# A depthwise convolution whose output stores move from the sync engine's queue to ScalarE's

## The chip, the cores and the metric

The kernel runs on one core of a Trainium2 chip. The metric is the device time of one execution in microseconds. Three runs of the kernel before took 786.66, 788.27 and 788.38 us; the median is 788.27 us. The profile is of another execution, which took 785.76 us, with a span of 784.0 us from its first to its last instruction.

## The reference

The input `x` has 32 images of 384 channels of 56 x 56 points, in float32. Each channel is convolved with its own 3 x 3 filter, with a border of one zero. Ahead of that, `x` is rounded down to a fixed-point grid and clipped, and each weight is rounded to a power of two with its sign:

```python
def round_to_fixed(x):
    q = jnp.clip(jnp.floor(x / delta) * delta, -bound, bound - 1)   # delta = 2**-16, bound = 2**15
    return x + jax.lax.stop_gradient(q - x)
def round_power_of_2(w):
    shift = jnp.round(jnp.log2(jnp.abs(w) + jnp.float32(1e-45)))
    shift = jnp.clip(shift, SHIFT_MIN, 0.0)                          # SHIFT_MIN = -14
    return w + jax.lax.stop_gradient(jnp.sign(w) * jnp.exp2(shift) - w)
out = jax.lax.conv_general_dilated(round_to_fixed(x), round_power_of_2(weight), window_strides=(1, 1),
    padding=((1, 1), (1, 1)), feature_group_count=C, dimension_numbers=('NCHW', 'OIHW', 'NCHW'))
```

## The kernel before

The images of a channel are laid end to end in one line, each row with one zero behind it, and the line is cut into blocks of 128 points. A block lies across the 128 partitions, so a 3 x 3 filter becomes a banded matrix over the points of a block and its neighbour, and the convolution becomes matrix products. A tile is three channels: 2444 columns in (`TIN`), 2442 out (`TOUT`), float32, 128 partitions. So a tile's load moves 128 x 2444 x 4 bytes = 1.251 MB and its store 1.250 MB, 2.50 MB together. There are 128 tiles. The host lays out the input and reads back the output in this form, so that each transfer is 128 rows of 9.8 KB.

A tile passes through these steps, each on one engine, in buffers used in turn (8 for `xb`, 4 each for `hi` and `lo`, 5 for `ob`):

- The sync engine loads `xb` (L106).
- `shift` scales it and moves it by a quarter of the grid. VectorE does this for four tiles of five (L219), ScalarE for each fifth, tiles 4, 9, 14 and so on (L134).
- VectorE's `high_part` clips it into `hi` in float16 (L230), and `rest` writes what is left back to `xb` (L237).
- ScalarE's `low_part` makes the low float16 part `lo` (L142), and VectorE's `clip_low` clips that (L244).
- TensorE's `convolve` multiplies both parts with the tile's bands and sums them in PSUM, in two halves (L289).
- ScalarE's `evict` copies each half from PSUM to `ob` (L150), and the sync engine stores `ob` (L111).

The bands of the tiles to come are built beside this, one batch a tile: TensorE multiplies (`build_bands`, L273), ScalarE copies them out (`evict_bands`, L157). VectorE rounds the weights of the first 48 channels at the start and the others after tile 7.

No planner sets the order. Each engine's list of work is written out by hand, and semaphores connect the lists. An engine takes its list strictly in turn, so an instruction that waits holds all those behind it.

The sync engine sends out eight loads without a wait. Then, in step t, it waits until `low_part(t)` is done, which frees the buffer, and issues the load of tile t + 8; then it waits until both halves of tile t - 2 are evicted and issues that tile's store. All loads and stores are thus in one DMA queue, in this order. At the very end it waits for all stores.

ScalarE's list for tile t is: `low_part(t)`; `shift(t + 2)` where it falls to ScalarE; the second half of tile t - 2, `evict(t - 2, 1)`; one batch of `evict_bands`; the first half of tile t - 1, `evict(t - 1, 0)`. The first half of a tile waits until the store of five tiles earlier has landed, since that store reads the same `ob` buffer (L148). ScalarE's queue issues two small transfers at the start, `spread` and `ones`, and none after that.

Of the kernel before, what the change touches and what calls it, by code (L numbers as in the profile page):

```python
# [8 lines left out]
P = 128  # L9
# [9 lines left out]
TILES = C // CH  # L19
# [10 lines left out]
BUILD_K = JOIN * TAPS  # L30
ONES = 2 * P + P
XB, HB, LB, OB = 8, 4, 4, 5
BEHIND = 2
EVERY, AT = 5, 4
assert JOIN * GROUP <= 512 // (PRODUCTS // 2)

# [13 lines left out]
def conv_kernel(nc, x_dram, w_dram, ones_dram, spread_dram, out_dram):  # L50
# [4 lines left out]
    with ctx:  # L55
        def sb(name, shape, dt):
            return ctx.enter_context(nc.sbuf_tensor(name, shape, dt))

        def sem(name):
            return ctx.enter_context(nc.semaphore(name))  # L60
# [4 lines left out]
        ob = sb("ob", [P, OB, TOUT], fp32)  # L65
# [15 lines left out]
        stored = [sem(f"stored{i}") for i in range(OB)]  # L81
# [6 lines left out]
        lo_made = sem("lo_made")  # L88
        lo_ready = sem("lo_ready")
        sums_ready = sem("sums_ready")  # L90
        evicted = sem("evicted")
# [5 lines left out]
        def act_shifts(t):  # L97
            return t % EVERY == AT
# [4 lines left out]
        @block.sync  # L103
        def _(sp):
            def load(t):
                sp.dma_start(xb[:, t % XB, :], x_dram[t * P:(t + 1) * P, :]).then_inc(x_in[t % XB], 16)  # L106

            def store(t):

                sp.wait_ge(evicted, (t + 1) * 2)  # L110
                sp.dma_start(out_dram[t * P:(t + 1) * P, :], ob[:, t % OB, :]).then_inc(stored[t % OB], 16)  # L111

            sp.dma_start(w0[:, :], w_dram).then_inc(w_in, 16)
            for t in range(XB):
                load(t)
            for step in range(TILES + BEHIND):
                t = step + XB
                if t < TILES:

                    sp.wait_ge(lo_made, t - XB + 1)  # L120
                    load(t)
                if step >= BEHIND:
                    store(step - BEHIND)

            for s in range(OB):
                sp.wait_ge(stored[s], 16 * len(range(s, TILES, OB)))

        @block.scalar
        def _(act):
            def shift(t):  # L130

                x = xb[:, t % XB, :]
                act.wait_ge(x_in[t % XB], (t // XB + 1) * 16)
                nc.scalar.activation(x, x, ACT.Copy, scale=UNIT, bias=-QUARTER).then_inc(act_shifted, 1)  # L134

            def low_part(t):

                act.wait_ge(rest_ready, t + 1)
                if t >= LB:

                    act.wait_ge(sums_ready, (t + 1 - LB) * 2)
                nc.scalar.activation(lo[:, t % LB, :], xb[:, t % XB, :], ACT.Copy,  # L142
                                     scale=-BELOW_ONE, bias=-TO_HALF_GRID).then_inc(lo_made, 1)

            def evict(t, h):
                if h == 0 and t >= OB:

                    act.wait_ge(stored[t % OB], t // OB * 16)  # L148
                act.wait_ge(sums_ready, t * 2 + h + 1)
                nc.scalar.activation(  # L150
                    ob[:, t % OB, :].rearrange("p (c n) -> p c n", c=CH)[:, :, h * HALF:(h + 1) * HALF],
                    sums[:, h, :, 0:HALF], ACT.Copy).then_inc(evicted, 1)

            def evict_bands(group, i):

                act.wait_ge(band_sums, group * STEP + i + 1)
                nc.scalar.activation(  # L157
                    bands[:, group % 2, :, i * BATCH:(i + 1) * BATCH].rearrange("p c (n j) -> p c n j", n=PRODUCTS),
                    band_ps[:, :, 0:JOIN * GROUP].rearrange("p n (j c) -> p c n j", c=GROUP),
                    ACT.Copy).then_inc(bands_ready, 1)  # L160


            act.dma_start(spread[:, :], spread_dram).then_inc(spread_in, 16)  # L163
            act.dma_start(ones[:, :], ones_dram).then_inc(ones_in, 16)
            for i in range(STEP):
                evict_bands(0, i)
            for t in range(TILES):
                low_part(t)
                if t + 2 < TILES and act_shifts(t + 2):
                    shift(t + 2)  # L170
                if t > 1:
                    evict(t - 2, 1)
                if t > 0:
                    if t - 1 + STEP < TILES:
                        evict_bands((t - 1) // STEP + 1, (t - 1) % STEP)
                    evict(t - 1, 0)
            evict(TILES - 2, 1)
            evict(TILES - 1, 0)
            evict(TILES - 1, 1)

        @block.vector
        def _(dve):
# [166 lines left out]
```

## Time and profile before

| | before |
|---|---|
| median of three runs | 788.27 us |
| profiled execution | 785.76 us |
| its span | 784.0 us |
| VectorE (DVE) busy | 746.5 us, 95% |
| ScalarE (ACT) busy | 704.5 us, 90% |
| TensorE (PE) busy | 619.9 us, 79% |
| mean granted clock of TensorE | 0.978 |
| DMA queue of the sync engine | 320.34 MB, 98.4% of the engines' span |
| mean DMA rate over the span | 409 GB/s |

Busy time is the union of an engine's instructions; issuing a DMA and waiting do not count. The DMA row says how long the packets of that queue took, as a share of the time of the core's 16 DMA engines. The DMA engines, VectorE and ScalarE are all near full by these shares, so the shares alone don't say which of them sets the time. In the rows further down, a line such as L150 is a line of the kernel, `q` behind an engine's name (SPq, ACTq) is its sequencer, which waits and issues DMAs, and `out<-in` names the buffers.

### The profile page before, as it was taken

How to read it: one execution, taken by the hardware profiler on the slowest of the kernel's cores; microseconds unless marked ns; L12 is line 12 of the kernel's file. 1: busy time of each engine (PE TensorE's matmuls, PEld its weight loads, DVE VectorE, ACT ScalarE, POOL GpSimd, SP SyncE). 2: the span in 40 equal slices, each digit the busy share in tenths (PEclk: the TensorE clock that was granted, in tenths of full speed). 3: DMA queues.
4: the chain of work that ended last, by engine and by line, in shares of the span. 5: the costliest groups of instructions: out<-in, count | busy, mean ns of one | idle time of the engine just before them, and what ended most of it. 6: DMA issues, size and time to landing. Idle time of an engine off the chain costs nothing.

```text
span 784.0 us, 9036 instructions
## 1 busy us (share of the span) xinstructions
PE 619.9 (79%) x3584; PEld 337.4 (43%) x3584; DVE 746.5 (95%) x523; ACT 704.5 (90%) x538; POOL 0.2 (0%) x4
## 2 busy tenths in 40 slices
PE   3786788788788788788788788798788787798786
PEld 1343444444444444444444444344344344354343
DVE  8899999999999999999999999999999999999992
ACT  3896999999999999999989989889989999899885
POOL 0000000000000000000000000000000000000000
PEclk9998999999999999999999999999999999999999
DMA  9999999999999999999999999999999999999976
GB/s 371 406 380 363 380 413 418 421 425 422 421 423 424 423 422 423 423 424 422 423 423 423 424 423 424 423 422 424 421 424 424 424 423 421 422 424 422 401 297 261
DMA packets 37157, 320.96 MB, mean 409 GB/s; under 512 B 4204, under 2 KB 4348, under 8 KB 4348
## 3 DMA queue, kind: packets, MB, share of 16 engines
q1 hardware_dynamic: 36948, 320.34, 98.4%
q8 instruction: 28, 0.46, 0.2%
q14 instruction: 13, 0.11, 0.0%
q10 hardware_dynamic: 168, 0.06, 0.0%
HBM read 160.34 MB, written 160.04 MB: 409 GB/s over the span
## 4 chain that ended last, share of the span: by engine, by line
DVE 42%; DMA 37%; ACT 9%; issue 9%; PE 2%; ACTq 0%
DMA out_rows<-ob 36%; DVE xb L237 21%; DVE hi L230 11%; DVE xb L219 7%; ACT lo L142 5%; DVE lo L244 3%; ACT ob L150 2%; ACT xb L134 2%; PE sums L289 2%; PE band_ps L273 1%; ACT bands L157 1%; DMA ones<-ones_rows 1%; DVE wd L211 0%; ACTq L163 0%; DVE wp L207 0%
## 5 line engine op out<-in xcount | busy, mean ns | idle before, releaser
L289 PE MATMUL sums<-hi,bands 128*128 128x407 f16 x1536 | 525.3, 342 | 143.6 <-ACT ob L150 73.0
L289 PE MATMUL sums<-lo,bands 128*128 128x407 f16 x1536 | 524.9, 342 | 0.0
L150 ACT ACTIVATE ob<-sums 128x1221 f32<-128x1221 f32 x256 | 306.2, 1198 | 48.1 <-DMA out_rows<-ob 28.0
L237 DVE SCALAR_TENSOR_TENSOR xb<-hi,xb 128x2444 f32<-128x2444 f16 x128 | 345.9, 2702 | 0.0
L142 ACT ACTIVATE lo<-xb 128x2444 f16<-128x2444 f32 x128 | 287.9, 2250 | 13.5 <-DVE xb L237 13.5
L289 PEld LDWEIGHTS sums<-hi,bands 128*128 128x128 f16 x1536 | 151.6, 99 | 299.6 <-ACT ob L150 109.2
L230 DVE TENSOR_SCALAR hi<-xb 128x2444 f16<-128x2444 f32 x128 | 183.4, 1433 | 15.7 <-ACT xb L134 15.7
L289 PEld LDWEIGHTS sums<-lo,bands 128*128 128x128 f16 x1536 | 151.5, 99 | 104.1 <-issue 7.0
L219 DVE TENSOR_SCALAR xb<-xb 128x2444 f32<-128x2444 f32 x103 | 147.5, 1432 | 0.1
L157 ACT ACTIVATE bands<-band_ps 128x768 f16<-128x768 f32 x128 | 105.5, 824 | 11.2 <-PE band_ps L273 11.2
L244 DVE TENSOR_SCALAR lo<-lo 128x2444 f16<-128x2444 f16 x128 | 102.0, 797 | 4.9 <-ACT lo L142 4.9
L273 PE MATMUL band_ps<-wd,ones 72*128 72x192 f16 x512 | 67.1, 255 | 14.3 <-ACT bands L157 7.3
L273 PEld LDWEIGHTS band_ps<-wd,ones 72*128 72x128 f16 x512 | 47.7, 101 | 36.3 <-ACT bands L157 10.2
L134 ACT ACTIVATE xb<-xb 128x2444 f32<-128x2444 f32 x25 | 55.7, 2228 | 0.0
L211 DVE TENSOR_SCALAR wd<-wp,spread 72x48 f16<-72x48 f32 (+1 forms) x16 | 3.8, 312 | 0.1
L194 DVE TENSOR_SCALAR wa<-w 72x48 int32<-72x48 int32 (+1 forms) x2 | 0.5, 255 | 3.1 <-DMA w<-w_rows 3.1
L157 ACT ACT_TABLE_LOAD x1 | 1.3, 1283 | 1.7 <-PEq L338 1.7
L197 DVE SCALAR_TENSOR_TENSOR wg<-wp,wa 72x48 f32<-72x48 f32 (+1 forms) x2 | 0.7, 355 | 0.1
L203 DVE SCALAR_TENSOR_TENSOR wa<-w,wg 72x48 f32<-72x48 f32 (+1 forms) x2 | 0.7, 355 | 0.1
L198 DVE SCALAR_TENSOR_TENSOR wg<-wg,wp 72x48 f32<-72x48 f32 (+1 forms) x2 | 0.7, 354 | 0.1
L206 DVE TENSOR_TENSOR wa<-wg,w 72x48 f32<-72x48 f32 (+1 forms) x2 | 0.7, 354 | 0.1
L204 DVE TENSOR_TENSOR wg<-wa,wp 72x48 f32<-72x48 f32 (+1 forms) x2 | 0.7, 354 | 0.1
(8 smaller groups left out, 2.6 us busy)
## 6 DMA issues: line engine op xcount, KB each, us to landing
xb<-x_rows SPq DMA_DIRECT2D x128, 1222.0 KB, 21.6
out_rows<-ob SPq DMA_DIRECT2D x128, 1221.0 KB, 22.7
w<-w_rows SPq DMA_DIRECT2D x1, 108.0 KB
ones<-ones_rows ACTq DMA_DIRECT2D x1, 54.0 KB
spread<-spread_rows ACTq DMA_DIRECT2D x1, 2.2 KB
```

Of the source, the lines that this page charges most:

```text
L134: nc.scalar.activation(x, x, ACT.Copy, scale=UNIT, bias=-QUARTER).then_inc(act_shifted, 1)
L142: nc.scalar.activation(lo[:, t % LB, :], xb[:, t % XB, :], ACT.Copy, scale=-BELOW_ONE, bias=-TO_HALF_GRID).then_inc(lo_made, 1)
L150: nc.scalar.activation(ob[:, t % OB, :].rearrange("p (c n) -> p c n", c=CH)[:, :, h * HALF:(h + 1) * HALF], sums[:, h, :, 0:HALF], ACT.Cop ...
L157: nc.scalar.activation(bands[:, group % 2, :, i * BATCH:(i + 1) * BATCH].rearrange("p c (n j) -> p c n j", n=PRODUCTS), band_ps[:, :, 0:JO ...
L197: step(nc.vector.scalar_tensor_tensor(g, p, SQRT2_UP, a, ALU.mult, ALU.is_le))
L211: last = nc.vector.tensor_scalar(wd[:, j, some], p, spread[:, j:j + 1], 1 / UNIT, ALU.mult, ALU.mult)
L219: nc.vector.tensor_scalar(x, x, UNIT, QUARTER, ALU.mult, ALU.subtract).then_inc(x_shifted, 1)
L230: nc.vector.tensor_scalar(hi[:, t % HB, :], xb[:, t % XB, :], -HI_LIMIT, HI_LIMIT, ALU.max, ALU.min).then_inc(hi_ready, 1)
L237: nc.vector.scalar_tensor_tensor(x, hi[:, t % HB, :], -TO_HALF_GRID, x, ALU.add, ALU.subtract).then_inc(rest_ready, 1)
L244: nc.vector.tensor_scalar(part, part, LO_LOWEST, LO_HIGHEST, ALU.max, ALU.min).then_inc(lo_ready, 1)
L273: last = nc.tensor.matmul(band_ps[:, n, 0:JOIN * GROUP].rearrange("p (j c) -> p j c", c=GROUP), ones[:, at:at + P], wd[:, :, group * GROUP ...
L289: last = nc.tensor.matmul(sums[:, h, c, 0:HALF], band, parts[k][:, first:first + HALF], start=(side == 0 and k == 0), stop=(side == 1 and ...
```

## The change

The stores leave the sync engine's list and enter ScalarE's. The sync engine is left with the loads, and each load waits for `low_part` of the tile eight before it, as before. On ScalarE the store of tile t - 2 is issued as the last item for tile t, behind `evict(t - 1, 0)`, on ScalarE's own DMA queue. It waits for the same count of evictions as before, which `evict(t - 2, 1)` completes, three items earlier in the list. For the last two tiles the order is `evict(126, 1)`, `evict(127, 0)`, store 126, `evict(127, 1)`, store 127. The number of transfers, their sizes, the buffers and the conditions under which buffers are used again stay as they are.

```diff
--- before.py
+++ after.py
@@ -30,7 +30,6 @@
 BUILD_K = JOIN * TAPS
 ONES = 2 * P + P
 XB, HB, LB, OB = 8, 4, 4, 5
-BEHIND = 2
 EVERY, AT = 5, 4
 assert JOIN * GROUP <= 512 // (PRODUCTS // 2)
 
@@ -105,22 +104,13 @@
             def load(t):
                 sp.dma_start(xb[:, t % XB, :], x_dram[t * P:(t + 1) * P, :]).then_inc(x_in[t % XB], 16)
 
-            def store(t):
-
-                sp.wait_ge(evicted, (t + 1) * 2)
-                sp.dma_start(out_dram[t * P:(t + 1) * P, :], ob[:, t % OB, :]).then_inc(stored[t % OB], 16)
-
             sp.dma_start(w0[:, :], w_dram).then_inc(w_in, 16)
             for t in range(XB):
                 load(t)
-            for step in range(TILES + BEHIND):
-                t = step + XB
-                if t < TILES:
-
-                    sp.wait_ge(lo_made, t - XB + 1)
-                    load(t)
-                if step >= BEHIND:
-                    store(step - BEHIND)
+            for t in range(XB, TILES):
+
+                sp.wait_ge(lo_made, t - XB + 1)
+                load(t)
 
             for s in range(OB):
                 sp.wait_ge(stored[s], 16 * len(range(s, TILES, OB)))
@@ -150,6 +140,11 @@
                 nc.scalar.activation(
                     ob[:, t % OB, :].rearrange("p (c n) -> p c n", c=CH)[:, :, h * HALF:(h + 1) * HALF],
                     sums[:, h, :, 0:HALF], ACT.Copy).then_inc(evicted, 1)
+
+            def store(t):
+
+                act.wait_ge(evicted, (t + 1) * 2)
+                act.dma_start(out_dram[t * P:(t + 1) * P, :], ob[:, t % OB, :]).then_inc(stored[t % OB], 16)
 
             def evict_bands(group, i):
 
@@ -174,9 +169,13 @@
                     if t - 1 + STEP < TILES:
                         evict_bands((t - 1) // STEP + 1, (t - 1) % STEP)
                     evict(t - 1, 0)
+                if t > 1:
+                    store(t - 2)
             evict(TILES - 2, 1)
             evict(TILES - 1, 0)
+            store(TILES - 2)
             evict(TILES - 1, 1)
+            store(TILES - 1)
 
         @block.vector
         def _(dve):
```

## Rows read from the trace of the kernel before

**Rows 1.** Two stretches: busy us of PE, PEld, DVE, ACT, POOL; clock, DMA share, GB/s.
```profile
294.00:392.00 98.00, 79.37 (x476) 43.85 (x474) 98.00 (x66) 94.45 (x73) 0.00 (x0) 1.00 1.01 423
392.00:490.00 98.00, 79.97 (x466) 43.38 (x464) 94.73 (x64) 89.62 (x69) 0.00 (x0) 0.98 1.01 423
```

**Rows 2.** Chain that ended last, early half: start us, us, what.
```profile
152.07 2.71 DVE xb L237
...
180.75 2.71 DVE xb L237
```

**Rows 3.** The chain in the late half.
```profile
414.70 23.49 DMA out_rows<-ob
...
438.22 0.02 ACT ob L150
...
444.77 23.41 DMA out_rows<-ob
...
715.42 23.46 DMA out_rows<-ob
```

**Rows 4.** DMA issues, median us to landing: stores 98:196, 294:392; loads, stores 392:490.
```profile
out_rows<-ob SPq DMA_DIRECT2D x18, 1221.0 KB, 14.0
...
out_rows<-ob SPq DMA_DIRECT2D x17, 1221.0 KB, 22.7
...
xb<-x_rows SPq DMA_DIRECT2D x17, 1222.0 KB, 23.5
out_rows<-ob SPq DMA_DIRECT2D x16, 1221.0 KB, 25.2
```

**Rows 5.** All stores: ns of an issue (min/median/max), first and last start, landing.
```profile
L111 SPq DMA_DIRECT2D out_rows<-ob x128: 332/343/347, 33.9 to 779.1; - x128
...
DMA to landing us min/median/max: 4.3/22.7/26.1
```

**Rows 6.** Stretches 20:60 and 60:100, columns as in rows 1.
```profile
20.00:60.00 40.00, 31.06 (x178) 17.03 (x179) 36.85 (x28) 37.10 (x28) 0.00 (x0) 1.00 1.00 393
60.00:100.00 40.00, 28.10 (x158) 15.12 (x157) 39.72 (x39) 31.91 (x26) 0.00 (x0) 0.91 0.97 372
```

**Rows 7.** Page, part 2: DMA rate in 40 slices of 19.6 us.
```profile
GB/s 371 406 380 363 380 413 418 421 425 422 421 423 424 423 422 423 423 424 422 423 423 423 424 423 424 423 422 424 421 424 424 424 423 421 422 424 422 401 297 261
```

**Rows 8.** All waits of VectorE: us in total, times, longest.
```profile
DVE hi L230 <- ACT xb L134: 15.7, 13, 1.8
DVE lo L244 <- ACT lo L142: 4.9, 2, 2.5
DVE wa L194 <- DMA w<-w_rows: 3.1, 1, 3.1
```

**Rows 9.** Waits of the sync engine's queue: us in total, times, longest.
```profile
SPq L106 <- ACT lo L142: 499.4, 120, 17.6
SPq L111 <- ACT ob L150: 187.4, 128, 7.8
```

**Rows 10.** Timeline of the sync queue and of ScalarE: start us, us, instruction.
```profile
385.04 0.34 SPq L111 DMA_DIRECT2D out_rows<-ob  x1
385.61 1.19 ACT L150 ACTIVATE ob<-sums 128x1221 f32<-128x1221 f32 x1
386.67 2.25 ACT L142 ACTIVATE lo<-xb 128x2444 f16<-128x2444 f32 x1
```

**Rows 11.** Waits of ScalarE in the stretch 100:380.
```profile
ACT lo L142 <- DVE xb L237: 7.1, 20, 0.4
```

**Rows 12.** Timeline of ScalarE at the end: idle us before, and what ended it.
```profile
773.70 1.19 ACT L150 ACTIVATE ob<-sums 128x1221 f32<-128x1221 f32 x1 [1.26 <-PE sums L289]
775.83 1.19 ACT L150 ACTIVATE ob<-sums 128x1221 f32<-128x1221 f32 x1 [0.95 <-PE sums L289]
```

**Rows 13.** All loads: us to landing.
```profile
DMA to landing us min/median/max: 5.6/21.6/24.1
```

**Rows 14.** The chain at the start.
```profile
1.38 5.51 DMA ones<-ones_rows
```

## The prediction, made before the change was run

> **What bounds the kernel now.** I read the stretches first, then the chain, then the transfers' times to landing, then the waits of single engines. The chain has two halves. Up to about 380 us it is VectorE with hardly a gap: VectorE is busy 98.00 of 98.00 us in the stretch 294:392 [rows 1], and the same instruction of five tiles later starts at 180.75 after 152.07, so five tiles take 28.68 us and one 5.74 [rows 2]. After 380 us the chain is a loop through the stores: a store is issued at 414.70, lands 23.49 us later, ScalarE's eviction that reuses its buffer starts at once (438.22), and the store of five tiles on goes out at 444.77 [rows 3]. From 414.70 to 715.42 there are ten such turns, 300.72 us for 50 tiles: 6.01 us a tile.
>
> The reader could take that loop for a latency that a shorter queue would cut. The times to landing say otherwise [rows 4]. While VectorE set the pace, a store's landing grew from 14.0 us (98:196) to 22.7 us (294:392), and stayed near 25 once the loop had closed. Transfers thus came in faster than they were served: in the 196 us between the middles of these stretches 196/5.736 = 34.2 tiles were offered, and serving them took 196 + 8.7 = 204.7 us, 5.99 us for one load and one store together. That agrees with 6.01 of the late half, from other rows. So the DMA engines serve a tile in 6.0 us from early on, VectorE needs 5.74, and the difference piles up in the queue until five output buffers hold no more. The store wait is how the DMA rate reaches ScalarE; it is not a cost of its own. (The page's mean of 423 GB/s would be 2.50 MB / 423 = 5.91 us a tile; a transfer lands with its last part, so the slower figure counts.)
>
> How much could the order of the transfers alone give back? 128 tiles at 6.0 us are 768 us, the first load is issued at 1.2, and an undisturbed store needs 4.3 us where its share of the 6.0 is 3.0 [rows 5]: 768 + 1.2 + 1.3 = 770.5 of 784.0, so 13.5 us are gaps. Of these the stretches 20:60 and 60:100 at 393 and 372 GB/s against 423 make 2.8 + 4.8 us [rows 6], and the first slice at 371 makes 2.4 [rows 7]. VectorE is busy 36.85 and 39.72 of 40 us there, and its whole list of waits has no load of x in it [rows 8]: too little was asked of the DMA engines, and a second queue asks for no more. Some 3.5 us are left for the end. That is the most that a better order can win.
>
> **The change, part by part.**
>
> *Taken from the sync engine:* 128 waits and 128 issues. Its queue stands 499.4 us waiting for ScalarE's low parts [rows 9]; it is never late with a load, and a load's own condition comes later in ScalarE's order than the store's ahead of it. Gain 0. The 187.4 us that it waits for evictions are nobody's loss either.
>
> *Added to ScalarE's queue:* 128 issues of 343 ns [rows 5], 44 us in all, each with a wait on `evicted` for an eviction that stands two instructions earlier, so the wait is over when it is reached. Queued behind it is the next tile's `low_part`, on which VectorE's `clip_low` and TensorE wait. The cover is the eviction just dispatched: it runs 1.19 us from 385.61, and `low_part` starts 386.67, 0.13 us before it ends [rows 10], so the sequencer works ahead of the engine by at least that. If it gets to the issue as the eviction starts, 0.34 lies inside 1.19 and costs 0. No row shows a DMA issue between two activations, so the other bound: ScalarE is busy 94.45 us in a stretch of 98/5.736 = 17.1 tiles [rows 1], 5.53 a tile. All of the issue exposed and one overlap of 0.1 lost make 5.97; with the 7.1 us in 280 that it waits for VectorE anyway [rows 11], 0.15 a tile, 6.12. I take 0, since the one nearest row, the overlap, shows dispatch ahead; the upper end is (6.12 - 6.01) x 125 = +14 us.
>
> The Trainium skill, "TensorE: Matmul & The Clock Gate", section "Architectural detail: the array is 16× 32×32, not 1× 128×128", gives ScalarE an instruction queue eight deep. By it the issue is hidden whole, the 0 that I take; the rows here show only the last 0.1 us of running ahead.
>
> *Stores go out later.* Today one is issued 0.02 us after its eviction; tomorrow behind `evict_bands` and the dispatch of the next eviction, 385.04 against 385.61 plus the sequencer's step, so 0.6 to 0.8 us later [rows 10]. Three places feel it. (a) Early, while the queue is short, half the work comes up to 0.8 us late, once: +0.4. (b) In the loop the 6.6 us between landing and next issue become 7.4, so a store may spend only 22.7 instead of 23.5 in the queue, and the queue holds 0.8 us less. A tile is a load and a store, so ScalarE falls half of that behind: +0.4. (c) At the end store 126 waits for the dispatch of `evict(127, 0)`, 775.83 instead of 774.9 [rows 12]. It needs 4.3 us, to 780.2, beside the last store, issued at 779.1: they share 1.1 us, at half speed each that is at most 0.55, and I take +0.3. Bounds of the three together: 0, if all is hidden, and 0.8 + 0.8 + 1.1 = +2.7.
>
> *Two queues instead of one.* In one queue a store stands behind the loads issued ahead of it. With two, both have work nearly all the time: in the late half a load takes 23.5 us and a store 25.2 [rows 4], about four of each in hand. Served in turn, each queue gets a tile's half per 6.0 us, as now; both grow by the same 0.26 us a tile and the stores fill their buffers at about the same tile. No gain, no loss. Below zero this can go if two queues make the engines quicker; the end of that is VectorE's pace, (30.07 - 28.68) x 11.8 turns from 385 to 739 us = -16.4 us. No steady stretch has two busy queues, so the rate may fall too, and I use the same size as upper end. I take 0.
>
> The rule that speaks against any gain here is the Trainium skill's, "DMA: Bandwidth & Descriptors", section "Issuing engines are not separate DMA queues": DMAs from different engines run on the same 16 engines and interleave, and issuing from several saves only sequencer time. By that rule the sum would be the issue and the delay alone; that both queues together are no quicker is open in the rows.
>
> Sum: 785.76 of the profiled execution + 0 + 0 + 1.1 + 0 = 786.9. The median shown is 788.27, 2.5 above that execution (and the runs lie 1.7 apart), so in its terms 788.27 + 1.1 = 789.4.
>
> **Rivals.**
>
> *A. The engines move more with two queues (faster).* For it: 6.0 us a tile is slower than the 5.91 of the mean rate, so there is some slack inside. Against: the share of the engines' time is 1.01 in every steady stretch [rows 1]. Catching up that 0.09 gives 128 x 0.09 = -11.5, at most -16.4: 771.9 to 786.
>
> *B. Loads win the larger share (slower).* From the point where stores get less than half while loads are in hand, loads land soon (5.6 us is the shortest seen [rows 13]) and stores alone wait. The queue then holds 23.5 - 5.6 = 17.9 us less, ScalarE falls half of it behind, and at the end that work remains when no load is left to go beside it: up to +8.9, 797.2. For it: nothing orders the two queues. Against: the one transfer on ScalarE's queue beside the loads, 54 KB, landed 5.51 us after its issue [rows 14], while the sync engine sent out eight loads without a wait, some 24 us of work at 3.0 each; it was not held until they were done.
>
> *C. The issue is exposed on ScalarE (slower):* up to +14, 802.3, as worked out above. Against: ScalarE idles 8.4 of 98 us in the late half [rows 1].
>
> *D. The change does not separate the stores,* because both queues are drained in the order of issue: 788.3 to 789. The 54 KB transfer speaks neither way on this.
>
> **How the numbers follow.** The forecast has 0.55, with a range of its own of 788 to 791; A 0.23, B 0.12, C 0.07, D 0.03. A measurement of this kernel can tell 0.2% (1.6 us) from no change. Of the forecast 0.40 falls within that, 0.12 above and 0.03 below; of A 0.21 is faster and 0.02 the same; of B 0.11 slower and 0.01 the same; C is slower; D the same. So faster 0.24, same 0.46, slower 0.30. Leaving out a tenth at either end cuts A at about -9 and B and C at about +9: 779 to 797.
>
> **What would show it.** Right: five tiles still take 30.0 us in the late half, a store's landing stays over 20 us there and a load's near it, the rate stays 423 GB/s, and the store's issue comes within 0.2 us of the start of an eviction with `low_part` no later. A: a tile under 5.95 us and the wait of ScalarE for stores gone. B: loads landing in under 10 us, stores still over 20. C: ScalarE's gap ahead of `low_part` grown to 0.3 us, with VectorE waiting for it. The prediction fails outright if the rate with two queues differs from that with one by more than 0.2%.

## The result and the profile after

The changed kernel takes 779.17 us (median of four runs, 778.10 to 781.99), against 788.33 us for the kernel before in the same comparison (786.66 to 789.55). The ratio is 0.9896, with a 95% interval of 0.9877 to 0.9916: 1.0% faster, clear of the 0.2% that can be told apart. The forecast was "the same", 789.4 us, and the range began at 779.0. The profiled execution has a span of 776.8 us, 7.2 less than before; executions of one kernel lay up to 3.9 us apart in this comparison.

The stretches, with the columns of [rows 1] and [rows 6]: busy us of PE, PEld, DVE, ACT and POOL, granted clock, DMA share, GB/s.

```profile
60.00:100.00 40.00, 28.23 (x159) 15.11 (x157) 39.69 (x40) 31.92 (x25) 0.00 (x0) 0.91 0.95 374
...
294.00:392.00 98.00, 79.38 (x476) 43.95 (x474) 98.00 (x66) 94.48 (x72) 0.00 (x0) 1.00 1.01 426
392.00:490.00 98.00, 80.60 (x485) 44.77 (x482) 98.00 (x66) 93.69 (x73) 0.00 (x0) 1.00 1.01 427
```

In steady work the DMA engines move 426 to 427 GB/s where they moved 423. VectorE is busy without a gap in 392:490 too, where it lost 3.3 us before [rows 1]: its own pace lasts some 86 us longer. The early stretch 60:100 has hardly changed from 372 [rows 6].

The chain of waits in the late half; start us, us, what:

```profile
471.50 22.32 DMA out_rows<-ob
500.40 23.20 DMA out_rows<-ob
530.18 23.14 DMA out_rows<-ob
...
708.53 23.09 DMA out_rows<-ob
```

The loop of [rows 3] is still there. It closes at 471 us instead of 385, and a turn takes (708.53 - 500.40)/7 = 29.73 us, 5.95 us a tile, where it took 30.07 and 6.01.

ScalarE waits less for stores (us in total, times, longest):

```profile
ACT ob L140 <- DMA out_rows<-ob: 18.3, 23, 1.5
```

Before:

```profile
ACT ob L150 <- DMA out_rows<-ob: 28.0, 33, 1.6
```

The times to landing in 98:196, 294:392 and 588:686, after [rows 4]:

```profile
out_rows<-ob ACTq DMA_DIRECT2D x18, 1221.0 KB, 11.8
...
out_rows<-ob ACTq DMA_DIRECT2D x17, 1221.0 KB, 18.3
...
out_rows<-ob ACTq DMA_DIRECT2D x17, 1221.0 KB, 23.7
xb<-x_rows SPq DMA_DIRECT2D x16, 1222.0 KB, 24.8
```

A store's landing grows by 6.5 us in 196, where it grew by 8.7. Worked as in the prediction, serving a tile takes 202.5/34.2 = 5.92 us. Loads and stores still share evenly, about four of each in hand.

ScalarE's list around one store (its timeline; start us, us, instruction), after [rows 10]:

```profile
384.27 1.17 ACT L140 ACTIVATE ob<-sums 128x1221 f32<-128x1221 f32 x1
385.34 0.80 ACT L152 ACTIVATE bands<-band_ps 128x768 f16<-128x768 f32 x1
385.47 0.34 ACTq L147 DMA_DIRECT2D out_rows<-ob  x1
386.03 1.19 ACT L140 ACTIVATE ob<-sums 128x1221 f32<-128x1221 f32 x1
387.10 2.24 ACT L132 ACTIVATE lo<-xb 128x2444 f16<-128x2444 f32 x1
...
538.89 1.24 ACT L140 ACTIVATE ob<-sums 128x1221 f32<-128x1221 f32 x1
...
541.47 1.19 ACT L140 ACTIVATE ob<-sums 128x1221 f32<-128x1221 f32 x1 [0.64 <-DMA out_rows<-ob]
541.47 0.34 ACTq L147 DMA_DIRECT2D out_rows<-ob  x1
542.55 2.23 ACT L132 ACTIVATE lo<-xb 128x2444 f16<-128x2444 f32 x1
```

The first store's eviction ends at 385.44 and the store goes out at 385.47. In the list it stands behind the eviction that starts only at 386.03: the sequencer had handed that one over 0.56 us ahead of its start. The second store's eviction ends at 540.13, but the store goes out at 541.47, because the eviction ahead of it in the list first waits for an older store. Over all 128 stores the delay behind the own eviction is 0.62 us in the mean (43% at 0.03, the longest 2.94); before it was 0.02 to 0.03 for every store. In both places `low_part` still starts 0.11 to 0.12 us before the eviction ends, so the issue itself costs ScalarE nothing here.

Where the 7.2 us of the span came from follows from an account in bytes. Both kernels move 320.96 MB. The views of the transfers give what is moved in the first 100 us and in the last 60; the rate between is the rest divided by the time between.

| | MB in the first 100 us | GB/s between | MB in the last 60 us | span, us |
|---|---|---|---|---|
| before | 38.05 | 422.5 | 19.29 | 784.0 |
| after | 38.00 | 426.2 | 20.11 | 776.8 |

The rate accounts for 263.6 MB/422.5 - 263.6 MB/426.2 = 5.4 us, the 0.82 MB more at the end for 1.9 us, and the start for 0.1 us the other way: 7.2. These are single executions. The 1.9 us at the end are not shown to come from the split: the run with one queue on ScalarE, further down, moves the same 20.11 MB there.

### The profile page after: what moved, and what is told of

Same layout as the page of the kernel before. It is cut to its first block, busy times and chain, and to the rows that moved or that the text cites. A ratio compares the mean times of both kernels' runs of the same rounds, so it can differ in the third digit from the quotient of the medians.

```text
span 776.8 us, 9036 instructions
## 1 busy us (share of the span) xinstructions
PE 614.7 (79%) x3584; PEld 336.4 (43%) x3584; DVE 746.3 (96%) x523; ACT 704.6 (91%) x538; POOL 0.2 (0%) x4
## 2 busy tenths in 40 slices
DMA packets 37157, 320.96 MB, mean 413 GB/s; under 512 B 4204, under 2 KB 4348, under 8 KB 4348
## 4 chain that ended last, share of the span: by engine, by line
DVE 53%; DMA 27%; ACT 9%; issue 8%; PE 2%; ACTq 0%
DMA out_rows<-ob 27%; DVE xb L236 26%; DVE hi L229 14%; DVE xb L218 9%; ACT lo L132 4%; DVE lo L243 3%; ACT ob L140 2%; ACT xb L124 2%; PE sums L288 2%; ACT bands L152 1%; PE band_ps L272 1%; DMA ones<-ones_rows 1%; DVE wd L210 0%; ACTq L158 0%; DVE wa L202 0%
## 5 line engine op out<-in xcount | busy, mean ns | idle before, releaser
L243 DVE TENSOR_SCALAR lo<-lo 128x2444 f16<-128x2444 f16 x128 | 100.4, 784 | 5.0 <-ACT lo L132 5.0
```

Of the source, the lines that this page charges most:

```text
L243: nc.vector.tensor_scalar(part, part, LO_LOWEST, LO_HIGHEST, ALU.max, ALU.min).then_inc(lo_ready, 1)
```

## The experiments

The question was what raised the rate. Theory 1: a DMA engine serves a row faster when its two queues hold a load and a store at the same time. Theory 2: any two busy queues do it. Theory 3: it is ScalarE's issue of the stores, or their place. A second question was whether the DMA engines are the bound, as the prediction read it. Each ratio below is to the kernel before as timed beside that run (medians of 786.86 to 787.38 us), so runs are best compared by their ratios.

### Transfers alone

```diff
+    if phase == "E":
+        return [whole(kind, t) for t in range(n) for kind in ("load", "store")], []
+    if phase == "F":
+        return [whole("load", t) for t in range(n)], [whole("store", t) for t in range(n)]
+    if phase == "G":
+        return ([whole(kind, t) for t in range(0, n, 2) for kind in ("load", "store")],
+                [whole(kind, t) for t in range(1, n, 2) for kind in ("load", "store")])
```

The first list is the sync engine's, the second ScalarE's; up to eight transfers of a kind are in flight.

> No computation: only loads and stores of the kernel's size, in nine phases with all transfers awaited between them; the output is constant. A: 24 loads, one queue. B: 24 loads, every other one on ScalarE's queue. C, D: the same for stores. E: load and store in turn, one queue, 24 each. F: loads on the sync engine's queue, stores on ScalarE's. G: load and store in turn on both queues, even tiles on one, odd on the other. H, I: like E and F, but in pieces of 32 partitions. Theory 1 (each DMA engine is quicker when it alternates between a load row and a store row from two queues): E about 24 x 6.0 = 144 us and F about 143 or less, at 423 against 427 GB/s in their middles; B like A and D like C within 0.2%; G between E and F; I quicker than H. Theory 2 (any two busy queues are quicker than one): B quicker than A, D than C, by 0.5 to 1%, and G like F. Theory 3 (the order in the kernel, not the queues): E like F, H like I.

The nine phases A to I in order (start:end length, then DVE, POOL, clock, DMA share, GB/s):

```profile
13.63:86.94 73.31, 0.00 (x0) 0.00 (x0) 1.00 0.98 410
87.08:160.46 73.38, 0.00 (x0) 0.00 (x0) 1.00 0.98 409
160.54:233.72 73.18, 0.00 (x0) 0.00 (x0) 1.00 0.98 410
233.89:307.89 74.00, 0.00 (x0) 0.00 (x0) 1.00 0.97 406
308.03:455.66 147.63, 0.00 (x0) 0.00 (x0) 1.00 0.99 407
455.81:600.87 145.06, 0.00 (x0) 0.00 (x0) 1.00 0.99 414
601.01:749.50 148.49, 0.00 (x0) 0.00 (x0) 1.00 0.99 404
749.64:855.11 105.47, 0.00 (x0) 0.00 (x0) 1.00 0.98 380
855.25:958.21 102.96, 0.00 (x0) 0.00 (x0) 1.00 0.97 389
```

A second queue of the same kind gains nothing: loads 73.38 against 73.31, stores 74.00 against 73.18. Nor do two queues that each hold both kinds in step (G, 148.49 against E's 147.63). Loads on one and stores on the other take 145.06, 1.7% less than E, and in pieces 102.96 against 105.47. Theory 2 falls. So does the stores' place in theory 3, since nothing here waits on an engine; in F the stores are ScalarE's too, so its other half, the issuer, is left to the runs below.

The packet records of the traces say where in a transfer the time goes. A row of 9.8 KB takes 368 ns in nearly every case after the change, and hardly any row is shorter (366 at the least). Rows of exactly 368 ns, in the middle half of a phase or from 100 to 680 us of a kernel:

```
before, one queue           41%, mean 372.6 ns
after                       95%, mean 369.2 ns
transfers alone, A (loads)  46%, mean 370.7 ns
transfers alone, C (stores) 27%, mean 372.6 ns
transfers alone, E          66% of the loads, 63% of the stores, means 376.5 and 374.4 ns
transfers alone, F          100% of the loads, 95% of the stores, means 368.0 and 374.7 ns
transfers alone, G          62% of the loads, 55% of the stores, means 379.1 and 380.4 ns
```

In the kernels the two means differ by 0.9%, as the two rates do (422.5 and 426.2 GB/s). Most of that is a stretch of a few ns: without the rows above 400 ns (0.9% of them before, 0.4% after) the means are 371.3 and 368.4. In E and G, 3 to 9% of the rows are above 400 ns, and these add more there; so do 4% of the stores in this F. The stretch is not there from the start: in A, 98% of the rows begun between 33.6 and 38.6 us take 368 ns, and 6% of those between 53.6 and 58.6. In the pieces of I only 61% of the loads and 55% of the stores take 368 ns, so the pattern is shown for whole tiles.

The next two runs ask whether a queue must hold one kind alone, or whether a load and a store need only stand side by side (J: one queue begins with a store), and whether the roles can be swapped (K).

```diff
+    if phase == "J":
+        return ([whole(kind, t) for t in range(0, n, 2) for kind in ("load", "store")],
+                [whole(kind, t) for t in range(1, n, 2) for kind in ("store", "load")])
+    if phase == "K":
+        return [whole("store", t) for t in range(n)], [whole("load", t) for t in range(n)]
```

> No computation, transfers alone as in the first such run, 24 loads and 24 stores a phase, in the order F E G J K F E J; the output is constant. New: J, both queues with both kinds, but one begins with a load and the other with a store, so that a load and a store stand side by side; K, stores on the sync engine's queue and loads on ScalarE's. Theory 1 (a DMA engine is quicker when its two queues hold a load and a store at the same time): J and K like F, about 145 us; G and E 147.5 to 148.5; F, E and J the same at their second place within 0.3%. Theory 1b (a queue must hold one kind alone): K like F, J like G, 148. Theory 4 (it hangs on the phase's place in the run): the second F, E and J differ from the first.

> Transfers alone again, in the order A J G J G K F J G E; the output is constant. Theory 1 (a load and a store side by side in an engine's two queues): J about 144 us at each place, with G and E at 147.5 to 148.5, K and F 143 to 145. Theory 1b (each queue must hold one kind): J like G, 148, and the 143.9 of its second place before was chance. If J scatters between the two while K and F stay: queues with both kinds are quick only as long as load and store happen to stay side by side, and nothing holds them there.

The phases F E G J K F E J of the first of the two:

```profile
13.63:167.31 153.68, 0.00 (x0) 0.00 (x0) 1.00 0.94 391
167.58:316.09 148.51, 0.00 (x0) 0.00 (x0) 1.00 0.99 404
316.23:464.58 148.35, 0.00 (x0) 0.00 (x0) 1.00 0.99 405
464.73:613.55 148.82, 0.00 (x0) 0.00 (x0) 1.00 0.99 404
613.98:756.87 142.89, 0.00 (x0) 0.00 (x0) 1.00 1.00 420
757.30:900.92 143.62, 0.00 (x0) 0.00 (x0) 1.00 0.99 418
901.06:1048.70 147.64, 0.00 (x0) 0.00 (x0) 1.00 0.99 407
1048.85:1192.79 143.94, 0.00 (x0) 0.00 (x0) 1.00 1.00 417
```

Of the second (A J G J G K F J G E), the phases J, G and K that come second, third and sixth:

```profile
87.01:230.06 143.05, 0.00 (x0) 0.00 (x0) 1.00 1.00 420
230.49:380.54 150.05, 0.00 (x0) 0.00 (x0) 1.00 0.98 400
...
674.04:817.12 143.08, 0.00 (x0) 0.00 (x0) 1.00 1.00 420
```

K took 142.89 and 143.08, F 143.62 and 144.29 behind the first phase, E 147.64 to 148.51, G 148.35 to 150.05. J took 143.05, 143.44, 143.60 and 143.94, and once 148.82, with half of its rows stretched that time. The packet records show what was different. Take the middle half of a phase and look at the rows that begin in each microsecond. In that J over four fifths of them are of one kind in 84% of the microseconds, and in G in 68 to 76%: both queues moved loads, then both stores. In the quick Js this is so in 1 to 17%. So side by side is enough, and theory 1b, one kind to a queue, falls; but J's queues do not always stay side by side.

It is not enough that loads and stores mix over the core as a whole. From 400 to 680 us of the kernel before, loads are 30 to 70% of the rows begun in 90% of the microseconds, and still only 38% of the rows take 368 ns. That leaves the two queues within one DMA engine, as theory 1 has it; the packet records do not name the engine, so this last step is inferred.

Theory 4, that the place in the run counts, is left with one case: the first F, 153.68, the first phase of its run. Its transfers' first parts landed every 5.86 us, the last parts every 6.30 (load to load), so that at the end of the phase the slowest parts were 11 us behind. Why is open.

### One queue again, on ScalarE

```diff
-                sp.wait_ge(lo_made, t - XB + 1)
-                load(t)
+                if t + XB < TILES:
+                    load(t + XB)          # act.wait_ge(lo_made, ...), act.dma_start
                 if t > 1:
                     store(t - 2)
```

> Loads and stores both on ScalarE's queue, the stores issued where the changed kernel issues them, each load just ahead of them. Only the split of the queue is undone. Theories 1 and 2 (two queues make the engines quicker): back to the time of before, 788 us within 0.2%, 6.0 us a tile in the late half, 423 GB/s. Theory 3 (what counts is that ScalarE issues the stores, or their place): 779 us, 426 GB/s.

Measured: 788.67 us, ratio 1.002 (1.0004 to 1.0037) to the kernel before. In the stretch 400:680 it moves 423 GB/s (last column):

```profile
400.00:680.00 280.00, 229.56 (x1306) 123.75 (x1306) 268.48 (x177) 255.43 (x196) 0.00 (x0) 0.96 1.01 423
```

and in its chain five turns of the store loop take 687.19 - 536.52 = 150.67 us:

```profile
536.52 23.75 DMA out_rows<-ob
...
687.19 24.02 DMA out_rows<-ob
```

That is 6.03 us a tile, with ScalarE issuing every store just as in the changed kernel. For the rate, the split of the queue is what counts, not the issuer. That the time also comes out near that of before is a balance: 1.4 MB less than before in the first 100 us, with loads that stand later in ScalarE's list, and 0.8 MB more in the last 60.

### The roles swapped, and the stores on GpSimd

```diff
-                if t > 1:
-                    store(t - 2)
+                if t + XB < TILES:
+                    load(t + XB)          # on ScalarE; the sync engine issues all stores
```

> The loads issued by ScalarE on its queue and the stores by the sync engine. Theory 1 (one kind of transfer to a queue, whoever issues): 779 us within 0.3%, 5.95 us a tile, rows of 368 ns. Theory 3 (the stores' issue by ScalarE): 787 to 788 us. Loads stand one eviction later in ScalarE's list than they could, and the early stretches may show that.

Measured: 779.22 us, ratio 0.9902 (0.9888 to 0.9916), 426.1 GB/s between. Theory 1, as expected, and theory 3 falls: with the stores back on the sync engine, each 0.02 to 0.03 us behind its eviction, the gain is the same.

```diff
+        @block.gpsimd
+        def _(pool):
+            for t in range(TILES):
+                pool.wait_ge(evicted, (t + 1) * 2)
+                pool.dma_start(out_dram[t * P:(t + 1) * P, :], ob[:, t % OB, :]).then_inc(stored[t % OB], 16)
```

> The stores issued by GpSimd, which does nothing else, on its own queue; loads on the sync engine's. Theory 1 (two queues, one of each kind, whoever issues): 779 us within 0.3%, 5.95 us a tile. Theory 3 (ScalarE as the issuer): 787 to 788 us. A third outcome, slower than 788, would mean that GpSimd's way of issuing costs by itself; the trace would then show stores issued late or the rate below 423 GB/s.

Measured: 783.44 us, ratio 0.9956 (0.9942 to 0.9971): neither 779 nor 788. The rate between is the fast one, 426.6 GB/s, with 95% of the rows at 368 ns. What is missing stands at both ends. The stretch 60:100 moves 346 GB/s where the change has 374:

```profile
60.00:100.00 40.00, 27.70 (x153) 14.79 (x154) 39.65 (x40) 31.86 (x25) 6.46 (x5) 0.91 0.90 346
```

and the stores' own line shows one reason (ns of an issue, min/median/max):

```profile
L176 POOL DMA_DIRECT2D out_rows<-ob x128: 531/533/4336, 35.9 to 776.5; - x128
```

An issue takes 0.53 us and up to 4.34, against 0.34 on ScalarE; the longest falls at 81.58 us. 36.55 MB are moved in the first 100 us against 38.00, and 18.92 MB in the last 60 us against 20.11. At 426 GB/s that is 3.4 and 2.8 us, and the span is 5.6 us longer than after the change. How much of it the issues make is not shown: they begin 0.29 us behind the eviction, less than the mean of 0.62 after the change, and the first eviction already starts 1.2 us later (29.04 against 27.81 us), before any store.

### By parity

```diff
+                if t < TILES and t % 2 == 0:        # sync engine: even tiles, loads and stores
+                    load(t)
+                if step >= 2 and step % 2 == 0:
+                    store(step - 2)
...
+                if t > 1 and t % 2 == 1:            # ScalarE: odd tiles, loads and stores
+                    store(t - 2)
```

> Even tiles' loads and stores on the sync engine's queue, odd tiles' on ScalarE's: two queues, but each with both kinds. Theory 2 (two queues): 779 us and 426 GB/s as with the change. Theory 1 (a load row beside a store row): rows meet by chance, so between, about 784 us and 424 to 425 GB/s. Theory 3 (the stores' issue): between as well, since half the stores are issued by ScalarE.

Measured: 783.73 us, ratio 0.9959 (0.9939 to 0.9978), right where theory 1 put it, but not for its reason. The rate between is 425.7 GB/s, nearly that of the change, with 89% of the rows at 368 ns; a turn of the loop takes 29.74 us (566.15 to 595.89):

```profile
566.15 22.36 DMA out_rows<-ob
595.89 23.11 DMA out_rows<-ob
```

Issued one tile apart, a load of one queue may mostly meet a store of the other, as in phase J; the share of rows at 368 ns fits that, but the pairing itself is not shown. The loss is at the ends: 37.05 MB in the first 100 us (2.2 us) and 18.60 in the last 60 (3.5 us). Why the split by parity loses there is open.

### More output buffers

```diff
-XB, HB, LB, OB = 8, 4, 4, 5
+XB, HB, LB, OB = 7, 4, 4, 6
```

> The kernel before, one queue, with six output buffers instead of five and seven input buffers instead of eight. If the DMA engines' 6.0 us a tile is the bound, as the prediction read it: 788 us within 0.2%; VectorE's pace of 5.74 us a tile lasts some 22 tiles longer, until the stores' landing has grown to about 30 us, and the gain is given back at the end, when the queue drains. If the store's landing is a latency that costs by itself: the loop of five tiles in 30.0 us becomes one of six, the waits for stores go, and the time falls to about 772 us (16 us less).

> The changed kernel with six output buffers and seven input buffers. If the DMA engines are the bound after the change too, at 5.95 us a tile: 779 us within 0.2%, with VectorE's pace kept longer, perhaps to the end of the loads. If what is left of the waits for stores costs time by itself (18.3 us of waits): 771 us or less.

Measured: on the kernel before 787.99 us, ratio 1.0003 (0.9991 to 1.0015); on the changed kernel 778.86 us, 0.9895 (0.9879 to 0.9912). Neither moved (the change by itself has 0.9896). In the second, no wait of ScalarE for a store is left; its evictions wait for TensorE alone, and VectorE a little for loads (waits: us in total, times, longest):

```profile
ACT ob L140 <- PE sums L288: 24.0, 39, 2.1
DVE xb L218 <- DMA xb<-x_rows: 5.1, 7, 0.9
```

Waits of 18.3 us disappear and the time stays. That is what it looks like when a wait only passes on the rate of the DMA engines. On one queue the loop sets in later, and 23.1 of the 28.0 us of waits are left. The account in bytes shows a trade: one load less ahead costs at the start (36.53 MB against 38.00), one store more in hand wins at the end (21.49 against 20.11).

### Two additions that follow from the account

```diff
-XB, HB, LB, OB = 8, 4, 4, 5
+XB, HB, LB, OB = 8, 4, 3, 6
```

> The changed kernel with six output buffers and all eight input buffers; the room comes from lo, three buffers instead of four. By the account in bytes (bytes moved by 100 us, steady rate, bytes left for the last 60 us) the run with seven input buffers lost 1.4 MB early, having one load less ahead, and won 1.4 MB at the end, having one store more in hand. With eight it should keep the second alone: 1.4 MB at 425 GB/s is 3.2 us, 776 us. If the missing lo buffer holds TensorE or ScalarE up, or the end does not depend on the stores in hand: 779 us or more.

Measured: 777.10 us, ratio 0.9873 (0.9853 to 0.9892). The interval overlaps the change's own, so by the runs alone this is not told apart from the change. Its profile is: 38.09 MB in the first 100 us, 21.52 in the last 60, span 773.2.

```diff
-                if t == STEP - 1:
-                    quantise_weights(slice(EARLY, C))
+                if t == 0:                          # VectorE: the first four instructions
+                    ...
+        @block.gpsimd                               # the other seven, and the eight products into wd
```

> The changed kernel, with all but four of VectorE's instructions on the late weights (tile 7, about 6 us of pause) moved to GpSimd; the four stand at tile 0. If the DMA engines are the bound, the gap that the pause leaves in them (the stretch 60:100 at 374 GB/s) is carried to the end, and about 4 us less pause gives 3 to 4 us: 775.5 us. If VectorE's and the stores' chain is the bound and the DMA rate only follows it, VectorE's saving is the same 4 us but is swallowed by the waits in the late half: 779 us. GpSimd may slow VectorE where both use the same buffers' memory; then VectorE's instructions before tile 8 would be longer in the trace.

Measured on the changed kernel: 777.88 us, ratio 0.9883 (0.9869 to 0.9898), about 1 us by the ratios instead of the 3 to 4 expected, and not clear of the change's interval either. The gap did shrink, to 400 GB/s in 60:100:

```profile
60.00:100.00 40.00, 31.52 (x191) 17.43 (x190) 40.00 (x27) 37.79 (x28) 4.42 (x2) 1.00 0.99 400
```

But while GpSimd worked, VectorE's instructions ran longer, this one of its timeline 2.12 us instead of 1.43:

```profile
33.98 2.12 DVE L256 TENSOR_SCALAR hi<-xb 128x2444 f16<-128x2444 f32 x1
```

Only 0.65 MB more are moved by 100 us, 1.5 us.

> The run before this one and the late weights on GpSimd together. The account in bytes gives 3.2 us for the end and 1.3 us for the gap at 60:100 (38.3 instead of 37.6 MB by 100 us): 774.7 us. If the two gains are one and the same: 776 to 777 us.

Measured: 773.98 us (773.43 to 774.71), ratio 0.9839 (0.9825 to 0.9854): 1.6% under the kernel before, 0.6% under the change, with intervals that don't overlap. The account gave 774.7. Against the run with the late weights alone (0.9869 to 0.9898) the interval is clear too: with eight input buffers kept, the sixth output buffer, at the cost of one of `lo`, does win 3 to 4 us. The chain now has its longest stores at nearly 30 us, with VectorE in front of them until 605 us:

```profile
605.71 28.64 DMA out_rows<-ob
634.39 29.70 DMA out_rows<-ob
```

The account of all, in the columns used above:

| | MB first 100 us | GB/s between | MB last 60 us | span, us |
|---|---|---|---|---|
| one queue, on ScalarE | 36.66 | 422.1 | 20.11 | 785.9 |
| six output buffers, one queue | 35.76 | 422.7 | 20.14 | 787.0 |
| by parity | 37.05 | 425.7 | 18.60 | 783.3 |
| stores by GpSimd | 36.55 | 426.6 | 18.92 | 782.4 |
| queues swapped | 37.54 | 426.1 | 20.31 | 777.5 |
| six output buffers, two queues | 36.53 | 426.1 | 21.49 | 777.1 |
| late weights on GpSimd | 38.65 | 426.6 | 19.92 | 775.1 |
| six out, eight in | 38.09 | 426.2 | 21.52 | 773.2 |
| both additions | 38.56 | 426.5 | 21.54 | 771.6 |

The rate falls into two groups, 422.1 to 422.7 and 425.7 to 426.6. One queue for loads and stores gives the first, two queues in which loads stand beside stores the second.

## Why the prediction was wrong, point by point

**The bound: right.** The DMA engines set the time through the store loop. Six output buffers with seven input buffers, which end or shift those waits, leave both kernels where they were; and when the rate rose, the time fell, though the loop stayed.

**Two queues instead of one, taken at 0: this step failed.** The prediction had the steady service at 6.0 us a tile from both halves of the trace and saw that the mean rate allowed 5.91, yet it let the same 6.0 stand for two queues because no steady stretch showed two. It measured 5.95, and by the account in bytes the rate makes 5.4 of the 7.2 us of span. The error was to take a rate seen under one arrangement for a property of the engines. The prediction did not use what would have warned: the packet records of the kernel before, where 59% of the rows take longer than 368 ns. Whether two queues shorten them no row of before could say.

**"Both grow by the same 0.26 us a tile and the stores fill their buffers at about the same tile": wrong with it.** At 5.95 the surplus over VectorE's 5.74 is 0.21, and the loop closes at 471 us, not 385.

**The Trainium skill's rule** in "DMA: Bandwidth & Descriptors", section "Issuing engines are not separate DMA queues", that issuing from several engines saves only sequencer time, does not hold for loads beside stores here: 145.06 against 147.63 us for the same bytes with no computation, 426 against 423 GB/s in the kernel. For two queues of one kind, loads or stores, the runs agree with it, 73.38 against 73.31 us and 74.00 against 73.18.

**Rival A, at 0.23, was what happened,** and its size was near: 11.5 us by catching up 0.09 a tile; 0.06 came, and 9.2 us in the medians. That 9.2 lies so near is in part luck, since the rate gives 5.4 us by the account in bytes and the rest stands at the end. Its other sign, the wait of ScalarE for stores gone, did not come: 18.3 us of 28.0 are left. The argument against it, a DMA share of 1.01, was no argument: the share is 1.01 after as well, because a row that takes longer counts as busy all the same.

**The issue on ScalarE, 0 of a possible 14: right.** Where nothing waits, the sequencer runs 0.56 us ahead of the eviction, more than the 0.13 that the rows showed. That agrees with a queue as the Trainium skill gives ScalarE in "TensorE: Matmul & The Clock Gate", section "Architectural detail: the array is 16× 32×32, not 1× 128×128"; the rows show one instruction waiting in it, and no run here shows the depth of eight.

**Stores 0.6 to 0.8 us later, +1.1 in sum: the delay right in the mean, the cost wrong.** The mean is 0.62 us, by another mixture than forecast. The prediction placed every issue behind the *start* of the next eviction; where that eviction waits for nothing, only its hand-over counts and the store goes out after 0.03 us, and where it waits, for a store or for TensorE, the store waits with it, up to 1.6 us in the loop. The cost did not come. The stores on which the loop hangs are among the punctual ones, 530.18 for instance, and from the landing to the next issue the chain still takes 6.58 us (523.60 to 530.18) where it took 6.6. The swapped run, in which no store is late, takes the same 779.2 us, with loads that stand later in their list.

**"Some 3.5 us are left for the end; that is the most that a better order can win": too low.** The sum took 128 tiles at 6.0 us, which already holds much of what the end costs. In bytes, the last 60 us before moved 19.29 MB where 422.5 GB/s would have moved 25.35: 14.3 us. After the change 0.8 MB more are moved there, 1.9 us, and with six output and eight input buffers another 1.4 MB, 3.3 us. **"A second queue asks for no more" in the early gap: right,** 374 GB/s against 372. **Rival B** did not occur: loads and stores land equally late. **Rival D** is excluded by the time itself, and by F against E.

What stays open: why a row is stretched in one queue. The runs show when it is, and that in the kernel it is a few ns on most rows, not a cost per transfer; the cause within an engine was not reached.

## What to carry to other kernels

Where the DMA engines are the bound and loads and stores run all the time, put loads on one queue and stores on the other; here it was worth 0.9% of the rate in the kernel and 1.7 to 3.8% of the time of transfers alone, leaving out the first phase of a run, and a second queue of the same kind was worth nothing. When a wait for a transfer sits on the chain, work out from the growth of the times to landing whether the wait is a latency or the rate. If it is the rate, more buffers do not win back the time of the wait (18.3 us gone here, none won); they help only as far as they give the DMA engines more to do at the start and at the end. With the rate as the bound, keep the account in bytes: what was not moved at the start and at the end is paid in full.

## What was not expected of the hardware

A DMA share of 1.01 leaves room: the same share stands for 423 and for 427 GB/s. And the DMA engines drift apart. By the landing records, the parts of one load issued at 706.12 us in the kernel before land between 715.0 and 729.8 us, and of one issued at 699.40 after the change between 713.2 and 724.4; early on, at 112 us, the spread is 4.5 and 2.3 us. Over the 101 loads between, the first parts land every 5.89 us before and the last parts every 6.00; after the change it is 5.85 and 5.94. A transfer counts as landed with its last part, so the chain goes by the slower pace, 6.0 us a tile, while the mean rate gives 5.91.
